# Four graph layers in one kernel: row terms and weight products in pairs, and four stages rearranged

## The edit

The relation stage and the Chebyshev hops take rows in twos: both rows' three-part products, then both rows' plain float32 products. In the Chebyshev stage the attends stand behind every second row, and VectorE rounds a row of the first hop before it scores tiles instead of after. The square begins ahead of the first attends, which move between its units, and the row maxima on VectorE are dealt out anew. `x_high(0)` and `x_low(0)` stand at the beginning of the last Chebyshev pass and between its rounding loops. The plain copy of adj is loaded by two queues, four blocks each.

```diff
-        SQ_TILES = {0: (2, 3), 1: (4, 5), 2: (6, 7), 5: (8, 9), 6: (10, 11), 7: (12, 13), 8: (14, 15)}
-        SQ_SHIFT = {7: 4, 10: 5, 13: 6}
-        SQ_MAXIMA = (2, 2, 2, 1, 0, 2, 2, 2, 3, 0, 4, 4, 3, 3, 1, 1)
+        SQ_TILES = {0: (0, 1), 1: (2, 3), 2: (4, 5), 3: (6, 7), 6: (8, 9), 7: (10, 11), 8: (12, 13), 9: (14, 15)}
+        SQ_SHIFT = {2: 3, 5: 4, 11: 5, 14: 6}
+        SQ_MAXIMA = (0, 5, 3, 7, 0, 0, 0, 2, 2, 6, 0, 2, 1, 2, 3, 3)
...
-        HOP_TILES = {0: (3, 4), 1: (5, 6), 2: (7,), 4: (8, 9), 5: (10, 11), 6: (12, 13), 7: (14, 15)}
+        HOP_TILES = {1: (3, 4, 5, 6), 3: (7,), 5: (8, 9, 10, 11), 7: (12, 13, 14, 15)}
+        HOP_AHEAD = {0: (4, 5), 1: (6,), 2: (7,), 3: (8,), 4: (9, 10), 5: (11,), 6: (12, 13), 7: (14, 15)}
...
# SyncE
+            sp.wait_ge(unit_ready, place["sq", 2 * NB - 1] + 1)
+            sp.wait_ge(at_saved, 32 * NB)
+            for n in range(1, NB, 2):
+                sp.dma_start(at_lo_plain[:, :, n * P:(n + 1) * P], adj_c[n]).then_inc(plain_in[n], 16)
...
# TensorE, relation stage, pairs 1 to 3
-                for ib in range(NB):
+                for ib in range(0, 6, 2):
                     relation_hop(p, ib)
-                    relation_mix(p, ib)
+                    relation_hop(p, ib + 1)
                     if ib == 2:
                         weighted_inputs(p)
+                    relation_mix(p, ib)
+                    relation_mix(p, ib + 1)
...
-            attend(0)
-            attend(1)
             for u in range(2 * NB):
                 square(u)
                 if u == 0:
                     turn_dst(B - S - 1)
-                    turn_shift(3)
                     turn(PAIRS - 1, 0)
...
# TensorE, Chebyshev stage
-                for ib in range(NB):
-                    cheb_row(p, 0, ib)
-                    if more:
-                        for t in HOP_TILES.get(ib, ()):
-                            attend(base + t)
-                for ib in range(NB):
-                    cheb_row(p, 1, ib)
+                for hop in range(2):
+                    for ib in range(0, NB, 2):
+                        cheb_hop(p, hop, ib)
+                        cheb_hop(p, hop, ib + 1)
+                        cheb_add(p, hop, ib)
+                        cheb_add(p, hop, ib + 1)
+                        if more and hop == 0:
+                            for t in HOP_TILES[ib + 1]:
+                                attend(base + t)
...
# VectorE, Chebyshev stage
                 if more:
-                    for t in HOP_TILES[0]:
-                        scores(base + t)
+                    scores(base + 3)
+                else:
+                    x_low(0)
                 for ib in range(NB):
                     if p == 0 and ib + 2 < NB:
                         plain_low(ib + 2)
+                    low(p, 1, ib)
                     if more and ib == 3:
                         attended(S * p + S)
                     if more:
-                        for t in HOP_TILES.get(ib + 1, ()):
+                        for t in HOP_AHEAD[ib]:
                             scores(base + t)
-                    low(p, 1, ib)
-                    if more and ib == 4:
+                    if more and ib == 5:
                         attended_stats(S * p + S)
...
-                if not more:
-                    x_low(0)
...
# GpSimd
-            for n in range(NB):
+            for n in range(0, NB, 2):
                 pool.dma_start(at_lo_plain[:, :, n * P:(n + 1) * P], adj_c[n]).then_inc(plain_in[n], 16)
```

More of the change, by code:

```diff
@@ L211, in zq @@
             return ((r3r, r4r), (r0r, r1r))[q][lo][:].rearrange("p (n s d) -> p n s d", n=NB, s=Q4)
-        SQ_TILES = {0: (2, 3), 1: (4, 5), 2: (6, 7), 5: (8, 9), 6: (10, 11), 7: (12, 13), 8: (14, 15)}
-        SQ_SHIFT = {7: 4, 10: 5, 13: 6}
-        SQ_MAXIMA = (2, 2, 2, 1, 0, 2, 2, 2, 3, 0, 4, 4, 3, 3, 1, 1)
-        assert sum(SQ_MAXIMA) == 4 * NB
+        SQ_TILES = {0: (0, 1), 1: (2, 3), 2: (4, 5), 3: (6, 7), 6: (8, 9), 7: (10, 11), 8: (12, 13), 9: (14, 15)}
+        SQ_SHIFT = {2: 3, 5: 4, 11: 5, 14: 6}
+        SQ_MAXIMA = (0, 5, 3, 7, 0, 0, 0, 2, 2, 6, 0, 2, 1, 2, 3, 3)
+        assert sum(SQ_MAXIMA) == 4 * NB + NB // 2
         place, kinds = {}, []
@@ L253, in gnn_kernel @@
         unit("a", "wsd")
-        for ib in range(3):
+        for ib in range(4):
             unit_at(ib)
[L256 to L259, removed]
+        for ib in range(0, NB, 2):
             unit("d", "row", 0, ib)
[L261 to L264, removed]
+            unit("d", "row", 0, ib + 1)
+            if ib == 0:
+                unit_at(4)
+            if ib == 2:
+                unit_at(5)
+                unit_at(6)
+            if ib == 4:
+                unit_at(7)
+                unit_x(1, 0)
+        unit_x(1, 1)
         for p in range(1, PAIRS):
@@ L271, in gnn_kernel @@
                 unit("d", "row", p, ib)
-                if ib == 4:
+                if ib == 5:
                     if p == PAIRS - 1:
@@ L275, in gnn_kernel @@
                     unit_turn(p - 1, 0)
-                if ib == 5:
+                if ib == 6:
                     unit_head(p - 1, 0)
@@ L279, in gnn_kernel @@
                         unit_x(p + 1, 0)
[L280 to L288, removed]
+            unit("a", "dst", S * p - S)
+            unit_turn(p - 1, 1)
+            if p + 1 < PAIRS:
+                unit_x(p + 1, 1)
+            unit_head(p - 1, 1)
+            if p > 1:
+                unit("a", "shift", S * p - 2 * S)
         for u in range(2 * NB):
@@ L292, in gnn_kernel @@
                 unit("a", "dst", B - S - 1)
-                unit("a", "shift", 3)
                 unit_turn(PAIRS - 1, 0)
@@ L469, in _ @@
             dst_to_row(5)
+            keep_h(6)
             spread_dst(5)
-            shift_to_row(3)
-            keep_h(6)
             dst_to_row(6)
             keep_h(7)
+            shift_to_row(3)
             dst_to_row(7)
@@ L682, in cheb_first, with cheb_hop @@
                 ready(times_w(b, ib, w2[:, 0, :], True), "y", p, ib)
-            def cheb_row(p, hop, ib):
+            def cheb_hop(p, hop, ib):
                 if p == 0 and hop == 0:
@@ L694, in cheb_row, with cheb_add @@
                                          start=(jb == 0 and n == 0), stop=False)
-                ready(times_w(b, ib, w2[:, hop + 1, :], False), "h", p, hop, ib)
+            def cheb_add(p, hop, ib):
+                ready(times_w(place["h", p, hop, ib] % RING, ib, w2[:, hop + 1, :], False), "h", p, hop, ib)
             def conv_transposes(p):
@@ L757, in _ @@
             ready(nc.tensor.matmul(ring[:, bank("wsd"), 0:2], att_w_t, a_sd[:], start=True, stop=True), "wsd")
-            for ib in range(3):
+            for ib in range(4):
                 transposes_adj(ib)
-            for ib in range(2):
+            for ib in range(0, NB, 2):
                 relation_hop(0, ib)
+                relation_hop(0, ib + 1)
                 relation_mix(0, ib)
[L763 to L772, removed]
+                relation_mix(0, ib + 1)
+                if ib == 0:
+                    weighted_inputs(0)
+                    transposes_adj(4)
+                    weighted_sums(0)
+                if ib == 2:
+                    transposes_adj(5)
+                    transposes_adj(6)
+                if ib == 4:
+                    transposes_adj(7)
+                    transposes_x(1, 0)
+            transposes_x(1, 1)
             for p in range(1, PAIRS):
@@ L777, in _ @@
                     turn_dst(S * p - S - 1)
-                for ib in range(NB):
+                for ib in range(0, 6, 2):
                     relation_hop(p, ib)
-                    relation_mix(p, ib)
+                    relation_hop(p, ib + 1)
                     if ib == 2:
                         weighted_inputs(p)
-                    if ib == 3:
+                    relation_mix(p, ib)
+                    relation_mix(p, ib + 1)
+                    if ib == 2:
                         weighted_sums(p)
[L785 to L803, removed]
-            attend(0)
-            attend(1)
+                if p == PAIRS - 1:
+                    turn_shift(1)
+                turn(p - 1, 0)
+                relation_hop(p, 6)
+                relation_mix(p, 6)
+                if p == 1:
+                    pe.wait_ge(wsd_done, 1)
+                heads(p - 1, 0)
+                if p + 1 < PAIRS:
+                    transposes_x(p + 1, 0)
+                relation_hop(p, 7)
+                relation_mix(p, 7)
+                turn_dst(S * p - S)
+                turn(p - 1, 1)
+                if p + 1 < PAIRS:
+                    transposes_x(p + 1, 1)
+                heads(p - 1, 1)
+                if p > 1:
+                    turn_shift(S * p - 2 * S)
             for u in range(2 * NB):
@@ L1039, in _ @@
                 at_high(ib)
-                if ib == 2:
+                if ib == 3:
                     copy_weighted(0)
```

(55 more changed lines are left out.)

## What the kernel has to compute

```python
# L0: relation
res = si[:, :, None] + sj[:, None, :] + adj[None] * w_r + g_b
x = ln(x + einsum('bij,bjd->bid', res, x) @ weight + bias)
# L1: attention over the non-zeros of adj
h = x @ w
e = leaky_relu(e_src[:, :, None] + e_dst[:, None, :], 0.2)
x = ln(x + softmax(where(adj > 0, e, -inf)) @ h)
# L2: two Chebyshev hops over adj (twice, with the same matrix)
x1 = einsum('bnf,nw->bwf', x, adj)
x2 = 2.0 * einsum('bnf,nw->bwf', x1, adj) - x
x = ln(x + relu(concat(x, x1, x2, x1, x2) @ Theta1 + bias2))
# L3: three propagations by adj
x = ln(x + einsum('bnik,iok->bno', [x, A x, A A x, A A A x, A x, A A x, A A A x], weight_1))
```

## The kernel as it stood

| | |
|---|---|
| Median of 3 runs | 925.52 us (922.18 to 1093.04) |
| Profiled execution | 925.26 us, span 923.5 us |
| TensorE busy | 863.5 us (94%) |
| VectorE busy | 547.8 us (59%) |
| ScalarE busy | 293.3 us (32%) |
| GpSimd busy | 169.1 us (18%) |
| Chain that ended last | TensorE 72%, VectorE 16%, ScalarE 6%, issue 3%, DMA 2% |

### Profiler output for the unedited kernel

The page is one execution under the profiler, slowest core; times in us unless marked ns, Lnnn a source line. Parts: engine busy times, 40 slices in busy tenths (PEclk is TensorE's granted clock), DMA queues, the critical chain, the costliest instruction groups (busy, mean ns, idle before and its releaser), DMA issues.

```text
span 923.5 us, 14551 instructions
## 1 busy us (share of the span) xinstructions
PE 863.5 (94%) x5955; PEld 800.2 (87%) x5955; DVE 547.8 (59%) x1348; ACT 293.3 (32%) x595; POOL 169.1 (18%) x214
## 2 busy tenths in 40 slices
PE   5999989969899978899999999999989999999996
PEld 5999989859788878899999999999978888888885
DVE  3675687895498977977695769441413032124554
ACT  4152424254142344344343425333122222110000
POOL 2152414120141240123021302110110000002222
PEclk9999999989989999999999999999999999999999
DMA  9234213112536253020102000000930000290033
GB/s 304 72 127 183 87 75 138 47 62 99 203 111 211 93 179 118 23 70 1 47 24 70 1 2 1 1 1 2 285 80 1 1 1 1 55 289 21 3 89 91
DMA packets 70546, 75.49 MB, mean 82 GB/s; under 512 B 3728, under 2 KB 60368, under 8 KB 69456
## 3 DMA queue, kind: packets, MB, share of 16 engines
q1 hardware_dynamic: 61872, 49.19, 18.0%
q0 software_dynamic: 7168, 25.17, 7.9%
q10 hardware_dynamic: 1440, 0.20, 0.2%
HBM read 50.34 MB, written 24.22 MB: 81 GB/s over the span
## 4 chain that ended last, share of the span: by engine, by line
PE 72%; DVE 16%; ACT 6%; issue 3%; DMA 2%; ACTq 0%; POOL 0%; POOLq 0%; DVEq 0%; SPq 0%
PE ring L693 14%; PE ring L717 10%; PE ring L743 9%; PE att L643 9%; PE ring L592 8%; PE ring L657 5%; DVE r_plain L1239 4%; DVE r_plain L1242 3%; PE ring L663 3%; PE ring L729 3%; PE ring L731 3%; DVE unwanted L1220 3%; ACT r_plain L940 1%; ACT xq L990 1%; PE ring L601 1%
## 5 line engine op out<-in xcount | busy, mean ns | idle before, releaser
L693 PE MATMUL ring<-r,at_hi 128*128 128x256 f32 x1024 | 191.8, 288 | 0.0
L693 PEld LDWEIGHTS ring<-r,at_hi 128*128 128x128 f32 x1024 | 158.9, 191 | 0.0
L693 PE MATMUL ring<-r,at_lo 128*128 128x256 f32 x512 | 144.8, 283 | 0.0
L643 PE MATMUL att<-h_ext,r_plain 128*128 128x129 f32 x1024 | 128.2, 283 | 16.8 <-ACT r_plain L940 16.5
L643 PEld LDWEIGHTS att<-h_ext,r_plain 128*128 128x128 f32 x1024 | 122.8, 198 | 20.4 <-ACT r_plain L940 11.4
L940 ACT ACTIVATE r_plain<-r_plain,e_d 128x1024 f32<-128x1024 f32 x64 | 73.2, 1149 | 127.0 <-DVE r_plain L1242 127.0
L693 PEld LDWEIGHTS ring<-r,at_lo 128*128 128x128 f32 x512 | 97.8, 191 | 0.0
L592 PE MATMUL ring<-r,at_hi 128*128 128x256 f32 x512 | 95.8, 288 | 0.7 <-DVE at_lo L1173 0.5
L1324 DVE TENSOR_TENSOR r<-ring,r 128x256 fp32r<-128x256 f32 x32 | 13.5, 423 | 126.2 <-ACT r L1010 126.2
L1493 POOL TENSOR_TENSOR neg_m<-mv,minus_t 128x8 f32<-128x8 f32 x24 | 16.4, 685 | 383.1 <-DVE mv L1269 183.9
L717 PE MATMUL ring<-at_hi,r 128*128 128x512 f32 x256 | 82.4, 398 | 4.0 <-issue 4.0
(11 more groups left out here) (131 smaller groups left out, 1392.6 us busy)
## 6 DMA issues: line engine op xcount, KB each, us to landing
r_plain<-shift_row SPq DMA_DIRECT2D x8, 1024.0 KB, 4.7
square_kept<-r POOLq DMA_DIRECT2D x32, 256.0 KB, 2.6
xq<-in_x_dram SPq DMA_DIRECT2D x8, 512.0 KB, 8.0
r_plain<-in_adj_dram SPq DMA_DIRECT2D x8, 512.0 KB, 9.7
transposed_kept<-at_hi POOLq DMA_DIRECT2D x8, 512.0 KB, 3.9
transposed_kept<-at_lo POOLq DMA_DIRECT2D x8, 512.0 KB, 4.6
r_plain<-dst_row SPq DMA_DIRECT2D x8, 512.0 KB, 3.8
r_plain<-in_adj_dram POOLq DMA_DIRECT2D x8, 512.0 KB, 4.5
```

Source lines behind the costliest of these rows:

```text
L643: last = nc.tensor.matmul(att[:, k0, k * (D + 1):(k + 1) * (D + 1)], pt(g)[:, (b0 + k) * P:(b0 + k + 1) * P], h_ext[:, b % S, jb, :], star ...
L693: nc.tensor.matmul(ring[:, b, 0:S * D], a[:, jb, ib * P:(ib + 1) * P], z(hop, lo)[:, jb, :], start=(jb == 0 and n == 0), stop=False)
```

## A guess before measuring

TensorE, busy 863.5 of 923.5 us, was taken to bound the kernel, with no matmuls removed. 925 - 20 (closed gaps) + 63 (new waits) - 10 (waits replaced) + 7 (clock) = 965 us; 8 in 10 between 935 and 990.

## On the chip

The edit cost 7.9% of the run time.

The changed kernel takes 997.97 us as the median of six runs (991.3 to 1003.23), against 924.96 us for the kernel before; the ratio is 1.079, with a 95% interval of 1.075 to 1.083. One of the six runs of the kernel before, a slow one, took 1093.04 us and is left out of the ratio; the other five lie between 922.18 and 925.92 us. The profiled executions have spans of 995.4 and 923.5 us.

The account below looks back on a forecast made before the run.

Parts of the forecast that it names:

- The cause: First Chebyshev hop: VectorE rounds a row, ready only when its pair is multiplied, before scoring the next tiles, delaying TensorE's attends.
- the other side: Rival: rounding is no obstacle, scores run far enough ahead, only closed gaps count; 905 us; faster by over 2% given 0.09.
- Waits of 21 us a pass, 63 in three: First Chebyshev hop: idle times of 5, 4, 5 and 7 us after the four pairs, in each of three passes.
- Nothing for the rest of a pass: Chebyshev passes with attention: the sum held no term for a pass's beginning, only waits and clock.
- Minus 10 us for the present waits that are replaced: Three Chebyshev passes: about 10 us of waits already present are replaced by the new idle times.
- Plus 7 us for the clock: Chebyshev passes: gaps of 4 us also slow the clock behind them, costing 7 us more.
- Minus 20 us for closed gaps: Square 7 us, its start about 6, last layer's rounding 5, second queue some 2; together 20 us gained.
- The gap ahead of the last layer and the layer itself: Earlier rounding removes the 4.00 us gap before 672.91, with slow matmuls behind it: 5 us gained.
- the second queue: Loading the plain matrix by a second queue gives some 2 us.
- The beginning of the square: Start of the square, rid of two attends that waited for their exponentials: about 6 us gained.
- In the square: The 4.01 us wait before the 255.06 attend goes, as two more tiles stand ahead: about 7 us gained.
- Pairs give nothing by themselves: Hops and products: issuing them in pairs gains nothing by itself.

## Afterwards

### Why the prediction was right in its cause and wrong in its time

**The cause, right.** The forecast was slower, by 40 us, because VectorE would round a row of the first Chebyshev hop before scoring the next tiles, and the row is ready only when its pair is. This is the main cause of the outcome, 998 us instead of 925: with the pairs of rows kept and only the scores and exponentials put back ahead of the rounding, the kernel took 915.9 us, 82 us less. The pairs were not to blame: with single rows and the new order it took 1034 us. They cost about 3 us: with pairs and the scores ahead the three passes took 285.2 us, with the whole stage as before 282.2 us. The Trainium skill, page "DVE: scalar operands, raw-bit mode, write accounting and state across instructions", section 5 ("Flops that outlive an instruction"), says that the DVE's queue is one in-order queue. The trace agrees: before the rounding of the first row, VectorE stood idle for 5.10 us, with the scores of tile 4 behind that rounding in its program, although the tile buffer was free.

**The direction given as the other side, 905 us, did not come.** It held that scores run far enough ahead elsewhere. Nothing in the new order lets them: one tile is scored ahead of the first pair and none ahead of the second and the fourth.

**The size, wrong, and outside the range of 935 to 990 us.** The forecast was 60 us lost in the three Chebyshev passes that carry attention and 20 us gained elsewhere, 40 in all; the profiles show 82.8 lost and 10.9 gained, 71.9 in all. Two steps failed: a pass was taken to lose nothing but its waits for exponentials, and the closed gaps were taken at twice what they gave. The terms:

- *Waits of 21 us a pass, 63 in three.* In the second and third pass this is what is there: in the kernel whose waits were filled with matmuls of no use, idle time plus filled time before the eleven attends that wait in the second pass comes to 21.5 us (2.3 us before each of tiles 4, 6, 9, 11 and 14, 4.1 before 7 and 12, 0.4 before 5, 10, 13 and 15; 60 fills of 0.22 us are part of it). That it agrees so closely is in part luck, as the same sum gives 26.9 us in the first pass, which was priced like the others though there the rounding of the plain matrix, 1.23 us a block, stands between VectorE's scores.
- *Nothing for the rest of a pass: the step that failed.* The beginning of a pass, from its first transpose to its first hop row, grew by 2.8, 3.7 and 2.1 us; in the second pass it takes 14.8 us instead of 11.1 (453.45 to 468.28, against 431.26 to 442.36), with 1.96 instead of 0.24 us of waiting for ScalarE's copy. This wait is there with the pairs and gone without them, whatever the order of scoring. And each wait costs more than its idle time: behind a wait two sets of 16 attends start 2.45 us apart with 0.40 us of idle between them, where in an unbroken run they start 1.79 us apart. Over the waits of a pass that is about 2.4 us.
- *Minus 10 us for the present waits that are replaced.* Right in size: in the kernel before, the attends of the three first hops waited 6.8, 1.4 and 1.4 us.
- *Plus 7 us for the clock.* The mean granted clock fell from 0.98, 1.00 and 1.00 to 0.88, 0.91 and 0.93 in the passes. It lies between the two levels of 1.2 and 2.4 GHz because stretches of both are in it. Filling the waits brought it up again and the passes down by 3.9 us. That is not the whole of it, as the filled kernel keeps slow matmuls at the beginning of its second and third pass. By the rows of the changed kernel, the slow matmuls with no wait behind them took 4.0 us more than at full clock in the second pass (1.7 in its beginning, 2.3 in its first hop) and 2.2 us in the third; in the first they can't be told from VectorE's pace. So 7 was not too much. The Trainium skill, page "TensorE: Matmul & The Clock Gate", section "Terms", puts the penalty at the throttled time multiplied by what is missing of the clock. By that, an estimate: the means say 69 us at the lower level in the changed kernel and 18 us in the filled one, which would make 26 us of penalty between them. The measurement, 3.9 us, decides: slow matmuls cost time only where TensorE sets the pace, and here most of them stood in front of a wait.
- *Together, for the second pass:* 21.5 us of waits, less the 1.4 that it had before, plus 3.7 at its beginning, 2.3 for the clock in its first hop and 2.4 beside the idle times make 28.5 us, and 28.5 is what it lost. The first lost 27.6 us and the third 26.7.
- *Minus 20 us for closed gaps: the other step that failed.* Measured with the Chebyshev stage as before: 9.3 us; in the profile of the changed kernel 10.9 us. The gap ahead of the last layer and the layer itself gave what was said (3.9 and 1.6 us, for 5). For the second queue 2 us were forecast; no run shows it alone, and the first pass with the old order was 1.2 us shorter in all. The beginning of the square gave its 6: from the wait before the fourth pair's first values to the first square matmul 48.8 us became 39.5, of which 3.6 is two attends that moved. In the square, 14 tiles in 130.1 us became 16 tiles in 129.2; with 3.6 us for two more tiles that is 4.5 us gained, for 7. What was not foreseen is that the relation stage lost time.
- *Pairs give nothing by themselves.* They gave nothing, and in the relation stage something was lost: the second pair's sums are multiplied at 65.27 instead of 60.24 us, and the fourth pair's values at 152.55 instead of 147.84, 4.7 us later. The traces show new waits of TensorE for VectorE there, 1.18 and 0.99 us in front of the adjacency transposes (before, 0.66 there and 0.53 in front of a row), of which four blocks now stand ahead of the first row instead of three, and 2.05 us at 64.68 in front of the second pair's values. Part of it is the clock and not the program: the first 32 products of the layer took 5.73 us instead of 3.84, and in the kernel with filled waits, which has one more matmul ahead of everything, they took 3.84 again and the second pair's values came 2.6 us sooner, at 62.07. No run put this stage back alone, so the share of its order is read from the traces and not isolated.

### What to carry to other kernels

An engine that makes the next stage's input ahead of time must not have, in its program, a step in front of it that waits for this stage's result. Before rows are bunched, write the two programs side by side and mark, for each thing the consumer wants behind the bunch, the last thing its producer waits for; here the same bunches gave 998 or 916 us, by the order of scoring and rounding. A fallen clock is a sign of waits, and worth its own price only where the engine that has it sets the pace: look whether a wait stands behind the slow work before counting it.

### What the runs showed of the hardware

The same gap may or may not bring the clock down. Behind the first square unit TensorE stands still for 3.42 us in front of four transposes, in both of the following; the programs are the same up to there. The timeline of the changed kernel, and then that of the one with its Chebyshev stage as before:

```profile
201.77 0.65 PE L617 MATMUL ring<-ident,xq 128*128 128x128 f32 x4 [3.42 <-ACT xq L910]
202.26 3.74 PE L650 MATMUL att<-h_ext,r_plain 128*128 128x129 f32 x32
```

```profile
202.30 1.11 PE L616 MATMUL ring<-ident,xq 128*128 128x128 f32 x4 [3.42 <-ACT xq L907]
203.21 5.95 PE L649 MATMUL att<-h_ext,r_plain 128*128 128x129 f32 x32
```

The same 32 matmuls take 3.74 us in one and 5.95 in the other; the granted clock behind the gap is 1.00 in the first and 0.50, the lower of its two levels, in the second from 202 to 205 us. The whole square takes 129.2 us at a mean granted clock of 1.00 in the first and 133.5 us at 0.96 in the second; it ends at 321.3 or 326.1 us, a difference of 4.8 us between kernels whose programs agree that far, so a comparison of two kernels by that stage alone has that much play. Executions of one kernel differ in this too: of four of the second kernel, three took 915.9 to 917.8 us at a mean granted clock of 0.988 and one 912.7 us at 0.993. The Trainium skill, page "TensorE: Matmul & The Clock Gate", section "What's actually happening", says that the throttled state is the default and activity releases it; the traces agree in that the fall comes behind standing still, and add that the length of the gap alone does not tell whether it comes.

A row of the Chebyshev hop of 24 fast float32 matmuls and 4 plain ones behind it takes 3.32 us from one row's start to the next in the kernel before (408.18 to 411.50 in its chain), of which 2.87 + 0.45 us are the two kinds. Between the kinds nothing is lost, so there was nothing for the pairs to save: in the fourth pass of the changed kernel, which has no attention, a pair of rows takes 6.65 us (693.20 to 699.85), twice 3.32.
